# Head norms by a bit guess and three Newton steps on VectorE, and a new instruction order

## Chip, core and metric

One NeuronCore of a Trainium2 chip runs the whole kernel in one launch. The metric is the device time of that launch in microseconds (us); lower is better. TensorE (PE) does matrix products, VectorE (DVE) and ScalarE (ACT) do element work, GpSimd (POOL) does a little, and SyncE (SP) issues the transfers. The engines run side by side, each through its own list of instructions in a fixed order, and meet only at semaphores.

## What is computed

Eight sequences of 256 tokens with 128 features go through two layers. Layer 0 is a sparse latent attention and a mixture of experts, layer 1 is two attentions (a global one and one with a window of 32) and a small mixture. The change touches the head norm of layer 1:

```python
def qk_norm(x):
    return x * jax.lax.rsqrt(jnp.mean(x * x, axis=-1, keepdims=True) + EPS)      # EPS = 1e-6, 8 features

def global_latent_attn(x, wq, w_kv_down, w_k_up, w_v_up, wo):
    q = split_heads(x @ wq, H)                     # 16 heads
    latent = x @ w_kv_down
    k = split_heads(latent @ w_k_up, KVH)          # 4 heads
    v = split_heads(latent @ w_v_up, KVH)
    q, k = (rope(q, BASE_G), rope(k, BASE_G))
    q, k = (qk_norm(q), qk_norm(k))
    ...
x = x + global_latent_attn(rmsnorm(x, norm1_w), ...)
x = x + local_gqa_attn(rmsnorm(x, norm2_w), ...)    # the same head norm on q and k
```

## The kernel before

One sequence is one "row" r. Its work is cut into five stages, and each engine has a generator per stage that gives up control after every small piece: `early` (projections, index scores and the choice of the 32 best keys), `tile1` (queries of the second half of the row), `queries` (the sparse attention, 16 query steps u), `experts` (layer 0's mixture) and `later` (layer 1; `attention1(r, 0)` and `attention1(r, 1)`, then the small mixture). Three streams run at once: "q" holds the query stages, "e" the `tile1`, `experts` and `early` stages, "l" the `later` stages. `ORDER` has one string per engine; `run` reads it letter by letter and lets the named stream issue its next piece on that engine. So the order on every engine is written out by hand ahead of time. In the steady state row r's query steps run beside `experts(r-1)`, `early(r+1)` and `later(r-2)` or `later(r-1)`; one row takes 120.6 to 122.6 us. The attentions of rows 0 to 5 run beside the early stage of a row two later, those of rows 6 and 7 run in the drain at the end.

One attention of `later`, on its way to TensorE's first product: VectorE sums squares of the row (`ms`, L1478 to L1481), TensorE projects (L847), ScalarE copies the projection `pj` out with the row's scale (L1123). VectorE then squares it (L1484), sums over each head's 8 features into `ssh` (L1485, 128x40), copies v (L1487), and applies the rotation (L1491 twice, L1495). ScalarE meanwhile turns `ssh` into `rsh` = 1/sqrt with Ln (L1127) and Exp (L1130). VectorE multiplies (L1499), splits the product into three bf16 parts (L1500 to L1506) and spreads them (`q_terms` L446, `k_terms` L461), ScalarE spreads the first part (L1135, L1136), and TensorE's transposes (L863, L856) wait for both. VectorE copies their result to `qT` (L1515).

ScalarE evaluates Ln and Exp from different tables: between a Ln and the next Exp or Tanh, and back, an ACT_TABLE_LOAD stands in the program, put there from the order of ScalarE's instructions. Copy and Relu need none. Ln is also used in `early` (L1027, once a row) and in `soft_queries` (L991, twice a row); Exp is used in each query step (L1063), Tanh in the experts.

A query step u takes TensorE (`gather` L692, `scores0` L704 and L710, `turn_probs` L723 to L726, `values0` L739 and L742), VectorE (`got_rows` L1356, `top_scores` L1366, `norm_probs` L1373 and L1375) and ScalarE (`exp0` L1063, `probs_turned` L1073) in turn, and each waits for the one before.

VectorE's other work beside the attentions: ranking the keys of the next row (`rank_sum` L1263, `best_eight` L1273 to L1280), the queries (`low_queries` L1287, `near_queries` L1291 to L1294), the one-hot tables `hot_first`, `hot_low` and `hot_high` (L1334, L1344, L1346, made after a transfer that SP issues once the indices are there), and the layer norm (L1389, L1245 to L1255) whose result `x1` starts the experts on TensorE (L589, L781, L791).

In VectorE's chains `link` makes each instruction count up a semaphore and the next one wait for it.

Of the kernel before, what the change touches and what calls it, by code (L numbers as in the profile page):

```python
# [98 lines left out]
def layers(nc, x, consts, w, out, where):  # L99
    F, BF, U32 = mybir.dt.float32, mybir.dt.bfloat16, mybir.dt.uint32  # L100
    ACT, AX = mybir.ActivationFunctionType, mybir.AxisListType
    ctx = ExitStack()
    with ctx:
        def sb(name, shape, dt=F):
            return ctx.enter_context(nc.sbuf_tensor(name, shape, dt))
# [1493 lines left out]
        "eeeeeeeeqeeqqeqqqqqqqqqqqqqeqeqqqqeqqqqqeqqqeqqqqqqqeqqqqqeqqqeqqqqqqqeqeeqqqeqqeqqqqeqqqqqqqqqqqqqe"  # L1599
        "eqqeqqqeqeeqqqeqeqqqqeqeqqeeqqeeqqqeeqqeeqqeeqqqeeeeeeeqqqeqqlelqqqqqeqeeqqqqlqlqlqqqleqeeleqllelqqq"  # L1600
        "llqlqqqqlqleqqqlqqlqlqqqllqqeqeqlelleleeqqlqlqeqqlleeqqqeeqleqeqeqqqeeqqqqeeqleellqeeqqqleqqqqeleleq"
        "qqqqlelelqqleqqqqqqqqqqeqqeeqqqlelleeleqleqllqqlqeqqllqlqqlqqllqqlqlqlqqlqqqeqeqlelleleeqqlqlqeqqlle"
        "eqqqeeqleqeqeqqqeeqqqqeeqleellqeeqqqleqqqqeleleqqqqqlelelqqleqqqqqqqqqqeqqeeqqqlelleeleqleqllqqlqeqq"
        "llqlqqlqqllqqlqlqlqqlqqqeqeqlelleleeqqlqlqeqqlleeqqqeeqleqeqeqqqeeqqqqeeqleellqeeqqqleqqqqeleleqqqqq"
        "lelelqqleqqqqqqqqqqeqqeeqqqlelleeleqleqllqqlqeqqllqlqqlqqllqqlqlqlqqlqqqeqeqlelleleeqqlqlqeqqlleeqqq"
        "eeqleqeqeqqqeeqqqqeeqleellqeeqqqleqqqqeleleqqqqqlelelqqleqqqqqqqqqqeqqeeqqqlelleeleqleqllqqlqeqqllql"
        "qqlqqllqqlqlqlqqlqqqeqeqlelleleeqqlqlqeqqlleeqqqeeqleqeqeqqqeeqqqqeeqleellqeeqqqleqqqqeleleqqqqqlele"
        "lqqleqqqqqqqqqqeqqeeqqqlelleeleqleqllqqlqeqqllqlqqlqqllqqlqlqlqqlqqqeqeqlelleleeqqlqlqeqqlleeqqqeeql"
# [3 lines left out]
    "ACT": (
        "eeeeeeeeeeeqeeqqqqqqeeqqeeqeqqeqqeqqeeqqqeqqeqqeeqqeeqeeqeqqeqqqqqqqeeqeeeqqeqeqeeqqeeqqeqeqeeqeeqee"
        "qeeqeeqqelqeelqqlqeleqqeelqlqleeleelleqlllellqllqlqlqqqlqlqleeqlqleeelelqelqqlllqeeleqllleeqqeelleqe"
        "eqqeeqqeeeeqqqqlqlqllleqeqqeqqleqleeelqleeleelleqllelllqlqlqlllqlqqlqllqeeqlqleeelelqelqqlllqeeleqll"
        "leeqqeelleqeeqqeeqqeeeeqqqqlqlqllleqeqqeqqleqleeelqleeleelleqllelllqlqlqlllqlqqlqllqeeqlqleeelelqelq"
        "qlllqeeleqllleeqqeelleqeeqqeeqqeeeeqqqqlqlqllleqeqqeqqleqleeelqleeleelleqllelllqlqlqlllqlqqlqllqeeql"
        "qleeelelqelqqlllqeeleqllleeqqeelleqeeqqeeqqeeeeqqqqlqlqllleqeqqeqqleqleeelqleeleelleqllelllqlqlqlllq"
        "lqqlqllqeeqlqleeelelqelqqlllqeeleqllleeqqeelleqeeqqeeqqeeeeqqqqlqlqllleqeqqeqqleqleeelqleeleelleqlle"
        "lllqlqlqlllqlqqlqllqeeqlqleeelelqelqqlllqeeleqllleeqqeelleqeeqqeeqqeeeeqqqqlqlqlllqqqqqllqqlqlqlqqll"  # L1620
        "qllqlllllqllllqqqlqllleleeleleeleellelleelleeleelleellllllllllllllllllllllllllllllllllllllllllll"
    ),
    "DVE": (
        "eeeeeqqeeqeqeqeqeqeqeeeeeqeqqqeeqqqqqqqqeqeqqqqqqqeqqqeqqeqqqeeqeqqeeqeqqeqeqeeeeqeqqqeeqqqqeeqeqqee"
        "qeqqeeeeeeeeqqqeeeeqqqeeeqeqqeeeeeeelqqqeeqlllqqlqeqqleqleqqeeeqeqqeeeqeqqleqlqqellqeqellellqlqqlqel"
        "qeqeeqeqeeeeeqeqqeeeeeeeqqqeeqqqeeeleeqlqqeqeqellqleqeqellqllqeqqllqeqqlleqlleqqleleeeqeqqeeeqeqqlel"
        "qeqqlleqelqlellqlqqlqelqeqeeqeqeeeeeqeqqeeeeeeeqqqeeqqqeeeleeqlqqeqeqellqleqeqellqllqeqqllqeqqlleqll"
        "eqqleleeeqeqqeeeqeqqlelqeqqlleqelqlellqlqqlqelqeqeeqeqeeeeeqeqqeeeeeeeqqqeeqqqeeeleeqlqqeqeqellqleqe"
        "qellqllqeqqllqeqqlleqlleqqleleeeqeqqeeeqeqqlelqeqqlleqelqlellqlqqlqelqeqeeqeqeeeeeqeqqeeeeeeeqqqeeqq"
        "qeeeleeqlqqeqeqellqleqeqellqllqeqqllqeqqlleqlleqqleleeeqeqqeeeqeqqlelqeqqlleqelqlellqlqqlqelqeqeeqeq"  # L1630
        "eeeeeqeqqeeeeeeeqqqeeqqqeeeleeqlqqeqeqellqleqeqellqllqeqqllqeqqlleqlleqqleleeeqeqqeeeqeqqlelqeqqlleq"
        "elqlellqlqqlqelqeqeeqeqeeeeeqeqqeeeeeeeqqqeeqqqeeeleeqlqqeqeqellqleqeqellqlqlqqllqqqllqlqlqlqqqlqqqq"
        "qqqlqlllqlqllleeleeleeeeeleeeeeeeeeeeeleeleelleleeelllllllllllllllllllllllllllllllll"
    ),
# [59 lines left out]
```

## Time and profile before

| | |
|---|---|
| median of 3 runs | 1115.37 us (1106.64 to 1117.42) |
| the profiled execution | 1124.38 us, span 1122.6 us |
| busy: PE, DVE, ACT, POOL | 83%, 67%, 51%, 8% of the span |
| mean granted TensorE clock | 0.845 of full speed |
| chain that ended last: PE, DVE, ACT, issue | 59%, 19%, 10%, 8% of the span |

Busy shares are means over very different stretches, so the stretches of one steady row (459 to 580 us) and of the end (975 to 1123 us) say more than the table. "Granted clock" is TensorE's, in parts of its full speed. In a timeline or in the list of groups, the square bracket or the last column gives the idle time in front of an instruction and the engine whose instruction ended it.

### The profile page before, as it was taken

Reading aid. Unit: us, or ns where it says so; the run is one execution under the profiler, and the core shown is the slowest. Engines: PE = TensorE matmul, PEld = TensorE weight load, DVE = VectorE, ACT = ScalarE, POOL = GpSimd, SP = SyncE. Lnnn points to the kernel's source line nnn. Section 1 sums busy time; section 2 is a strip of 40 time slices with the busy share of each in tenths; the row PEclk is TensorE's granted clock in tenths of the full one; section 3 lists DMA queues with packets and bytes.
Section 4 is the critical chain, followed back from the end, with each engine's and each line's share of the span. In section 5 each row is a group of like instructions: output and inputs, shape, how many; then the busy total and the mean of one; then the engine's idle time right before and its main releaser. Section 6 shows DMA issues by size and latency. Waiting matters only on the chain.

```text
span 1122.6 us, 18451 instructions
## 1 busy us (share of the span) xinstructions
PE 928.3 (83%) x6280; PEld 577.9 (51%) x6280; DVE 757.0 (67%) x2756; ACT 570.5 (51%) x1448; POOL 91.2 (8%) x132
## 2 busy tenths in 40 slices
...
## 3 DMA queue, kind: packets, MB, share of 16 engines
...
q14 instruction: 43, 0.35, 0.1%
...
## 4 chain that ended last, share of the span: by engine, by line
PE 59%; DVE 19%; ACT 10%; issue 8%; DMA 1%; SPq 1%; POOL 0%; DVEq 0%; POOLq 0%; ACTq 0%
PE ps L692 6%; PE ps L791 5%; PE ps L811 5%; PE ps L792 4%; PE ps L605 4%; PE ps L704 3%; PE ps L903 3%; PE ps L739 2%; PE ps L710 2%; PE ps L726 2%; PE ps L856 2%; PE ps L892 2%; DVE rank_in L1263 2%; ACT pr L1159 2%; PE ps L885 2%
## 5 line engine op out<-in xcount | busy, mean ns | idle before, releaser
L1063 ACT ACTIVATE probs<-sc,neg_top 128x208 f32<-128x208 f32 (+1 forms) x128 | 56.7, 443 | 115.7 <-DVE neg_top L1366 114.6
L1159 ACT ACTIVATE pr<-ps 128x512 f32<-128x512 f32 x160 | 88.6, 594 | 36.3 <-PE ps L892 34.8
L1073 ACT ACTIVATE probsT<-ps 128x384 f32<-128x384 f32 x96 | 47.0, 489 | 103.0 <-PE ps L726 102.3
L1366 DVE CUSTOM_DVE_ANT_0 sc<-ps,cst 128x208 f32<-128x208 f32 (+1 forms) x128 | 43.9, 343 | 64.1 <-PE ps L710 48.2
L791 PE MATMUL ps<-xfT,w 128*128 128x256 f32 x224 | 75.2, 418 | 0.5 <-DVE hid L1423 0.4
L792 PE MATMUL ps<-xfT,w 128*128 128x256 f32 x224 | 69.8, 394 | 0.0
L1356 DVE TENSOR_TENSOR got<-ps,rank_turn 96x512 f32<-96x512 f32 x96 | 65.4, 681 | 5.0 <-PE ps L692 4.9
L1109 ACT ACTIVATE th<-ps 128x256 f32<-128x256 f32 x112 | 42.3, 383 | 50.9 <-PE ps L792 50.5
L1422 DVE SCALAR_TENSOR_TENSOR th<-th,ps 128x256 f32<-128x256 f32 x112 | 46.8, 417 | 31.2 <-ACT th L1109 30.6
L522 POOL TENSOR_TENSOR rstd<-var_e,cst 128x2 f32<-128x2 f32 x32 | 22.2, 694 | 556.2 <-DVE var_e L1251 556.2
L739 PE MATMUL ps<-probsT,lat_win 80*32 80x128 f32 (+1 forms) x256 | 57.2, 309 | 8.5 <-ACT probsT L1073 8.5
L811 PE MATMUL ps<-w,hid 128*128 128x128 f32 x448 | 63.9, 286 | 0.0
L704 PE MATMUL ps<-keysT,q_near 64*128 64x80 f32 (+1 forms) x256 | 63.3, 331 | 0.0
L692 PE MATMUL ps<-hot_low,k_split 128*96 128x512 bf16 x192 | 60.3, 427 | 0.0
L811 PEld LDWEIGHTS ps<-w,hid 128*128 128x128 f32 x448 | 54.1, 191 | 9.1 <-issue 8.1
L704 PEld LDWEIGHTS ps<-keysT,q_near 64*128 64x128 f32 x256 | 43.0, 208 | 19.4 <-issue 15.3
L791 PEld LDWEIGHTS ps<-xfT,w 128*128 128x128 f32 x224 | 38.9, 196 | 24.3 <-DVE hid L1423 18.6
L723 PE MATMUL ps<-cst,probs 128*128 128x128 f32 x96 | 31.3, 326 | 23.9 <-DVE probs L1375 23.9
L1423 DVE SCALAR_TENSOR_TENSOR hid<-th,ps 128x256 f32<-128x256 f32 x112 | 47.1, 421 | 3.8
L885 PE MATMUL ps<-qT,kT 64*128 64x512 bf16 x160 | 41.1, 436 | 9.7 <-ACT pr L1159 8.2
L739 PEld LDWEIGHTS ps<-probsT,lat_win 80*32 80x32 f32 (+1 forms) x256 | 19.1, 114 | 57.5 <-issue 45.6
L903 PE MATMUL ps<-pr,v 128*32 128x512 f32 x320 | 45.7, 638 | 2.7 <-ACT pr L1159 2.7
...
## 6 DMA issues: line engine op xcount, KB each, us to landing
...
hot_high<-idx_dram SPq DMA_DIRECT2D x8, 512.0 KB, 7.1
...
```

What stands on the lines that cost most here:

```text
L692: last = nc.tensor.matmul(ps[0:FE, GATH, :], k_split[0:rows, r % 2, k, kt, :], hot[0:rows, col:col + UQ * NR], start=(i == 0), stop=(i == ...
L704: last = nc.tensor.matmul(ps[:, SCO, 0:n], q_near[:, u, :], keysT[:, r % 2, ws(u):ws(u) + n], start=True, stop=True)
L739: last = nc.tensor.matmul(o, lat_win[0:n, r % 2, w, :], pt[0:n, 0, :], start=True, stop=(u < UF), skip_group_check=True)
L791: nc.tensor.matmul(bank[:, 0:S], w1[:, k, :], xfT[:], start=True, stop=True)
L792: nc.tensor.matmul(bank[:, S:2 * S], w2[:, k, :], xfT[:], start=True, stop=True).then_inc(up_ps.sem, 1)
L811: last = nc.tensor.matmul(ps[:, B0, t * D:(t + 1) * D], hid[:, b, t * P:(t + 1) * P], w3[:, b, :], start=(b == NGB and t == 0), stop=(b == ...
L885: last = nc.tensor.matmul(ps[:, C0 + k, :], kT[heads_rows(g), g // 2, kt * P:(kt + 1) * P], qT[heads_rows(g), g // 2, :, qt * P:(qt + 1) * ...
L903: last = nc.tensor.matmul(ps[32 * g:32 * g + 32, C2, :], v1[:, kt, g, :], pr[:, (KV * n + g) % PRS, :], start=(kt == 0 or a == 1), stop=(q ...
L1063: nc.scalar.activation(probs[:, u % 2, 0:n], sc[:, u % 2, 0:n], ACT.Exp, bias=neg_top[:, u % 2:u % 2 + 1], scale=-1.0, accum_out=total[:, ...
L1159: nc.scalar.activation(pr[:, i % PRS, :], ps[:, C0 + i % 2, :], ACT.Exp, scale=SCALE1)\
L1356: V.tensor_tensor(got[:, u % 2].rearrange("f k (q n) -> f (k q) n", n=NR), ps[0:FE, GATH, :].rearrange("f (q n) -> f q n", n=NR), rank_tur ...
L1423: V.scalar_tensor_tensor(hid[:, k, :], th[:, k % 2], 0.5, bank[:, S:2 * S], ALU.mult, ALU.mult).then_inc(hid_ok.sem, 1)
```

## The change

The two ScalarE instructions with their three signals (`mh_ok`, `ln_ok`, `rh_ok`) and the constant `eps` go. VectorE gets twelve linked instructions on 128x40 tiles in the piece that made `ssh` (call it HEAD): mean plus epsilon, a shift of the bit pattern by one, a subtraction from a constant that gives the first guess, and three Newton steps of three instructions each. The wait in front of L1499 goes.

```diff
+        msh = sb("msh", [P, NT, H1 + KV])
+        rsq = sb("rsq", [P, NT, H1 + KV])
+        rbits = sb("rbits", [P, NT, H1 + KV], I32)
...
-                act.wait_ge(mh_ok.sem, mh_ok.at(r, a + 1))
-                nc.scalar.activation(rsh[:].rearrange("p t h -> p (t h)"), ssh[:].rearrange("p t h -> p (t h)"), ACT.Ln,
-                                     bias=eps[:], scale=1.0 / HD).then_inc(ln_ok.sem, 1)
-                act.wait_ge(ln_ok.sem, ln_ok.at(r, a + 1))
-                nc.scalar.activation(rsh[:].rearrange("p t h -> p (t h)"), rsh[:].rearrange("p t h -> p (t h)"), ACT.Exp,
-                                     scale=-0.5).then_inc(rh_ok.sem, 1)
-                yield
...
                 link(V.tensor_tensor(ro[:, 0], pj[:, :, 0:NQK], pj[:, :, 0:NQK], ALU.mult))
-                V.reduce_sum(ssh[:], ro[:, 0].rearrange("p t (h d) -> p t h d", d=HD), axis=AX.X).then_inc(mh_ok.sem, 1)
-                dve.wait_ge(mh_ok.sem, mh_ok.at(r, a + 1))
+                link(V.reduce_sum(ssh[:], ro[:, 0].rearrange("p t (h d) -> p t h d", d=HD), axis=AX.X))
+                link(V.tensor_scalar(msh[:], ssh[:], 1.0 / HD, 1e-6, ALU.mult, ALU.add))
+                link(V.tensor_scalar(rbits[:], msh[:].bitcast(I32), 1, None, ALU.logical_shift_right))
+                link(V.tensor_scalar(rsh[:].bitcast(I32), rbits[:], -1.0, 1597463007.0, ALU.mult, ALU.add))
+                for _ in range(3):
+                    link(V.tensor_tensor(rsq[:], rsh[:], rsh[:], ALU.mult))
+                    link(V.scalar_tensor_tensor(rsq[:], rsq[:], -0.5, msh[:], ALU.mult, ALU.mult))
+                    link(V.scalar_tensor_tensor(rsh[:], rsq[:], 1.5, rsh[:], ALU.add, ALU.mult))
                 V.tensor_copy(v1[:, :, :, 0:HD], pj[:, :, 2 * NQK:NPJ].rearrange("p t (g d) -> p t g d", d=HD))
...
-                dve.wait_ge(rh_ok.sem, rh_ok.at(r, a + 1))
```

All of `ORDER` for PE, ACT and DVE is new; POOL's differs in one letter near the start and SP's is the same. Read letter by letter, VectorE's pieces of a steady row around the two attentions stand as follows (number = query step, a4 = early stage, the rest as named above; `rope` is L1491 and L1495, `scale` L1499 to L1503, `spread` L1505 to L461):

```
before, attention 0:  top10 k_rot norm10 got11 HEAD rope q_low top11 scale spread q_near norm11 got12 qT ksplit qT rank_sum
after,  attention 0:  top9 k_rot HEAD rope norm9 got10 scale spread top10 q_low norm10 got11 qT q_near top11 qT ksplit norm11 got12 rank_sum
before, attention 1:  best3 norm14 got15 x3 ms hot_first top15 q_low HEAD norm15 rope q_near scale spread pre qT x1 top0 qT norm0 hot_low seam top1 hot_high
after,  attention 1:  norm14 got15 x3 ms best3 hot_first q_low top15 HEAD rope scale norm15 spread q_near qT hot_low pre hot_high x1 top0 qT norm0 seam
```

In the drain, row 6's second attention stood before as `pre HEAD x1 rope scale spread`, and stands now as `HEAD rope scale spread pre x1`. On TensorE the attention's first transposes (L863) move ahead of the query turns they followed, by up to some pieces. On ScalarE the pair Ln, Exp of the head norms is gone and the other pieces are interleaved a little differently.

## Rows read from the trace of the kernel before

**Rows 1.** The page: busy time (share of the span) x instructions, and the chain by engine.
```profile
PE 928.3 (83%) x6280; PEld 577.9 (51%) x6280; DVE 757.0 (67%) x2756; ACT 570.5 (51%) x1448; POOL 91.2 (8%) x132
...
PE 59%; DVE 19%; ACT 10%; issue 8%; DMA 1%; SPq 1%; POOL 0%; DVEq 0%; POOLq 0%; ACTq 0%
```

**Rows 2.** Busy time by stretch: length, PE, PEld, DVE, ACT, POOL, clock, DMA share, GB/s.
```profile
459.00:469.00 10.00, 5.73 (x52) 3.37 (x51) 8.93 (x38) 9.88 (x26) 1.82 (x3) 0.80 0.01 2
...
489.00:499.00 10.00, 9.96 (x86) 6.08 (x85) 8.96 (x34) 2.73 (x8) 1.13 (x1) 1.00 0.15 46
499.00:509.00 10.00, 5.62 (x41) 4.50 (x40) 8.14 (x18) 8.28 (x24) 3.61 (x5) 0.68 0.36 114
...
539.00:549.00 10.00, 10.00 (x85) 6.83 (x85) 6.94 (x18) 2.85 (x8) 0.00 (x0) 1.00 0.01 2
```

**Rows 3.** Groups on ScalarE: line, operation, tiles, count | busy us, mean ns | idle before.
```profile
L1130 ACT ACT_TABLE_LOAD x16 | 20.5, 1283 | 0.3
L1127 ACT ACT_TABLE_LOAD x9 | 11.5, 1283 | 0.2
...
L1127 ACT ACTIVATE rsh<-ssh,eps 128x40 f32<-128x40 f32 x16 | 5.2, 328 | 0.1
...
L1130 ACT ACTIVATE rsh<-rsh 128x40 f32<-128x40 f32 x16 | 3.8, 236 | 0.2
```

**Rows 4.** Small operations on VectorE, each shape by itself.
```profile
L1263 DVE SCALAR_TENSOR_TENSOR rank_in<-relu_i,idx_w,rank_in 128x96 f32<-128x96 f32 x24 | 7.7, 319 | 0.8
...
L1409 DVE TENSOR_TENSOR gt<-lg 128x64 f32<-128x64 f32 x16 | 3.5, 218 | 0.0
...
L1562 DVE TENSOR_TENSOR egate_c<-egate_c,small_c 128x16 f32<-128x16 f32 x8 | 1.4, 175 | 0.3
```

**Rows 5.** Timeline of VectorE, attention 0: start us, length us, instruction, [idle <-releaser].
```profile
448.95 0.16 DVE L1573 TENSOR_TENSOR small_c<-small_c,egate_c 128x2 f32<-128x2 f32 x1
449.14 0.62 DVE L1576 SCALAR_TENSOR_TENSOR pre_c<-e,small_c,x 128x128 f32<-128x128 f32 x2
...
458.38 0.47 DVE L1484 TENSOR_TENSOR ro<-pj 128x320 f32<-128x320 f32 x1
...
460.44 0.49 DVE L1495 TENSOR_TENSOR ro<-ro 128x320 f32<-128x320 f32 x1
...
462.47 0.49 DVE L1499 TENSOR_TENSOR ro<-ro,rsh 128x320 f32<-128x320 f32 x1 [0.69 <-ACT rsh L1130]
...
468.79 0.56 DVE L1294 TENSOR_TENSOR q_near_t<-q_turn 128x256 f32<-128x256 f32 x1
...
476.71 0.32 DVE L1263 SCALAR_TENSOR_TENSOR rank_in<-relu_i,idx_w,cst 128x96 f32<-128x96 f32 x1 [3.30 <-ACT relu_i L1048]
```

**Rows 6.** Timeline of TensorE and of ScalarE at attention 0.
```profile
467.42 0.58 PE L863 MATMUL ps<-ident_b,k_terms 128*128 128x128 bf16 x4 [4.13 <-ACT k_terms L1136]
...
459.26 1.28 ACT L1127 ACT_TABLE_LOAD   x1
460.56 0.33 ACT L1127 ACTIVATE rsh<-ssh,eps 128x40 f32<-128x40 f32 x1
```

**Rows 7.** Timeline of VectorE at attention 1.
```profile
500.42 0.49 DVE L1484 TENSOR_TENSOR ro<-pj 128x320 f32<-128x320 f32 x1 [1.48 <-ACT pj L1123]
...
513.60 0.60 DVE L1255 TENSOR_SCALAR x<-pre,mv,rstd 128x128 f32<-128x128 f32 x2 [0.23 <-POOL rstd L522]
...
515.46 1.28 DVE L1344 TENSOR_SCALAR hot_low<-hot_low,cst 128x4096 bf16<-128x4096 bf16 x1
...
518.74 1.27 DVE L1346 TENSOR_SCALAR hot_high<-hot_high,cst 64x4096 bf16<-64x4096 bf16 x1
```

**Rows 8.** The page's list of transfers: what, count, KB each, us to landing.
```profile
hot_high<-idx_dram SPq DMA_DIRECT2D x8, 512.0 KB, 7.1
```

**Rows 9.** The chain that ended last, in order of time, at row 7's first attention.
```profile
1036.05 1.00 ACT pj L1123 x2
...
1040.34 0.50 DVE ro L1499
```

More of the change, by code:

```diff
@@ L99, in layers @@
 def layers(nc, x, consts, w, out, where):
-    F, BF, U32 = mybir.dt.float32, mybir.dt.bfloat16, mybir.dt.uint32
+    F, BF, U32, I32 = mybir.dt.float32, mybir.dt.bfloat16, mybir.dt.uint32, mybir.dt.int32
     ACT, AX = mybir.ActivationFunctionType, mybir.AxisListType
@@ L1598 @@
     "PE": (
[L1599 to L1608, printed above, removed]
@@ L1609 @@
-        "eqeqeqqqeeqqqqeeqleellqeeqqqleqqqqeleleqqqqqlelqlqlqqqqqqqqqqqqqqqqqlqqllqqlqqqlqqllqlqqllqlqqqlqllq"
-        "lqllqleeelelleeleeleleeleeleeleelleelleleleelellllllllllllllllllllllllllllllllllllll"
+        "eeeeeeeeqeeqqeqqqqqqqqqqqqqeqeeqqqqqqqqqeqqqeqqqqqqqeqqqqqeqqqeqqqqqqqeqeeqqqeqqeqqqqeqqqqqqqqqqqqee"
+        "eqeeeeqqqeeqqeeqeqqqeeqqqqeeqqeeqeqqqeqeeqqqqqeqeqqeqeqeqeqqelqqlqqqqeqeqqqeqqlqqlqqleqeleqleqqllelq"
+        "qllqlqqqllqqlqqqlqlelqlqqqqqlqeqleeleleeelqqleeleeleeqleeleelqeqqelelqqeqqqeqqqqleqeqqqqleqqqqqeqqel"
@@ new lines @@
+        "qqlleqelqqqqqqqqqqeeeqqqqqlqqllqqeleeqleqlellqqqllqlqqqqllqqlqqqlqlelqlqqqqqlqeeeqlleleeleqqlqeeleel"
+        "eeleeleelqeqqelelqqeqqqeqqqqleqeqqqqleqqqqqeqqelqqlleqelqqqqqqqqqqeeeqqqqqlqqllqqeleeqleqlellqqqllql"
+        "qqqqllqqlqqqlqlelqlqqqqqlqeeqelleleeleqqlqeeleeleeleeleelqeqqelelqqeqqqeqqqqleqeqqqqleqqqqqeqqelqqll"
+        "eqelqqqqqqqqqqeeeqqqqqlqqlqlqeleeqleqlellqqqllqlqqqqllqqlqqqlqlelqlqqqqqlqeqeleleleeelqqleeleeleeqle"
+        "eleelqeqqelelqqeqqqeqqqqleqeqqqqleqqqqqeqqelqqlleqelqqqqqqqqqqeeeqqqqqlqllqqqeleeqleqlellqqqllqlqqqq"
@@ L1611 @@
+        "llqqlqqqlqlelqlqqqqqlqeqleeleleeelqqleeleeleeqleeleelqeqqelelqqeqqqeqqqqleqeqqqqleqqqqqeqqelqqlleqel"
+        "qqqqqqqqqqeeeqqqqqlqqllqqeleeqleqlellqqqllqlqqqqllqqlqqqlqlelqlqqqqqlqeeeqlleleeleqqlqeeleeleeleelee"
+        "lqeqqelelqqeqqqeqqqqleqeqqqqleqqqqqeqqelqqllqqlqqqqqqqqqqqqqqlqllqqlqlqqllqlqqllqlqqqqllqlqqqlqlqqlq"
+        "qqlqqqllleleeeleeleeleeleeleeleelleleeleeleelellllllllllllllllllllllllllllllllllllll"
     ),
     "ACT": (
-        "eeeeeeeeeeeqeeqqqqqqeeqqeeqeqqeqqeqqeeqqqeqqeqqeeqqeeqeeqeqqeqqqqqqqeeqeeeqqeqeqeeqqeeqqeqeqeeqeeqee"
@@ L1614 @@
[L1614 to L1618, printed above, removed]
@@ new lines @@
+        "eeqqqqqlqqqqqlqlelleqqeqqlqeelqqeelqlqeelleelleqllelllqllqlqlqqqllqleeqlqqleeeeleqleelleqllqeelleele"
+        "elleeeeqeqeeqqqqqlqqqqqlqlelleqqeqqlqeelqqeelqlqeelleelleqllelllqllqlqlqqqllqleeqlqqleeeelqeleelleql"
+        "lqeelleeleelleeeeqeqeeqqqqqlqqqqqlqlelleqqeqqlqeeqlqeelqlqeelleelleqllelllqllqlqlqqqllqleeqlqqleeeel"
+        "qeleeellqqlleelleeleelleeeeqeqeeqqqqqlqqqqqlqlelleqqeqqlqeelqqeelqlqeelleelleqllelllqllqlqlqqqllqlee"
+        "qlqqleeeelqeleeellqqlleelleeleelleeeeqeqeeqqqqqlqqqqqlqlelleqqeqqlqeelqqeelqlqeelleelleqllelllqllqlq"
@@ L1627 @@
[L1627 to L1631, printed above, removed]
@@ L1632 @@
-        "elqlellqlqqlqelqeqeeqeqeeeeeqeqqeeeeeeeqqqeeqqqeeeleeqlqqeqeqellqleqeqellqlqlqqllqqqllqlqlqlqqqlqqqq"
-        "qqqlqlllqlqllleeleeleeeeeleeeeeeeeeeeeleeleelleleeelllllllllllllllllllllllllllllllll"
+        "eeeeeqqeeeqeqeeqeqeqeqeeeqeqqqeeqqqqqqqqeqeqqqqqqqeqqqeqqeqqqeeqeqqeeqeqqeeqeqeeeeqeqeqeeqeeqeqeeeeq"
+        "eqeeeqeqqeeqqeeqeeeqqqeeqqqeeqeqqeeqeqleqeqllqqllqeqqleqleqqeqeqeqeeeqeqqlelqeqlqleeeqlllqleleqeqqlq"
+        "eleeqeqeeeeeeeeeeeeeeleeqqelqeqqeqqqeeqqqlleqlqqeeqeqqllllqeqqllqellqqllqeqqleqleqqeeeqeqqeeqeqqlelq"
```

24 lines of the change are left out of this document (12 added, 12 removed).

## The prediction

> **What bounds the kernel now.** I read the page first: TensorE is busy 83% of the span and holds 59% of the chain that ended last, VectorE 67% and 19%, ScalarE 51% and 10% [rows 1]. That says TensorE is the bound on average, and an average hides where. So next the busy time by stretch over one steady row [rows 2]. For most of the 120 us of a row TensorE has no gap: at 539 to 549 it is busy 10.00 of 10 us, VectorE only 6.94. Nothing on another engine counts there, unless it becomes later than its cover. But twice a row TensorE starves: at 459 to 469 (5.73 of 10) and at 499 to 509 (5.62 of 10). These are the places where the two attentions of a row prepare their queries and keys, the places that the change touches. In the first both helpers are full, VectorE 8.93 and ScalarE 9.88; in the second VectorE has 8.14 and ScalarE 8.28. In between, at 489 to 499, VectorE is at 8.96 beside a full TensorE: it has no room for much more work. The timelines then show what ends the waits. At attention 0 (site A below) TensorE stands 4.13 us in front of L863, released by ScalarE's `k_terms`; ScalarE had gone through a table load of 1.28 and the Ln of 0.33 [rows 6] and the load and Exp that follow, and VectorE waited 0.69 in front of L1499 for them [rows 5]. At attention 1 (site B) VectorE is the one that works without a pause, from L1484 at 500.42 to the layer norm `x1` at 513.60, with 0.23 of idle in front of that [rows 7], and `x1` releases the experts. So the kernel is bound by TensorE for some 100 us of a row and by VectorE and ScalarE, each in its turn, for the rest.
>
> **What is taken away.** ScalarE loses 16 Ln (328 ns) and 16 Exp (236 ns), 5.2 and 3.8 us [rows 3]. It loses table loads too, but not all 25 that stand at these two lines (9 and 16, 1283 ns each [rows 3]). Where a Ln of the early stage or of the queries stood ahead, the load to Exp at L1130 served all later work as well; now a later query step carries it. Stepping through ScalarE's order letter by letter, before and after, gives 69 loads before, the number in the trace, and 51 after: 18 fewer, 18 x 1.283 = 23.1 us. Together ScalarE gets 32 us lighter, of 570.
>
> The Trainium skill prices this otherwise (page "ScalarE: Activation LUTs", section "What ACT_TABLE_LOAD costs"): a switch of table set is to cost some 2.66 us, the load and a drain behind it of about the same length. Here the load starts at 459.26 and the Ln behind it at 460.56 [rows 6], 1.30 later, so the trace does not show the drain. By the page, an estimate, 18 loads would be 48 us instead of 23.
>
> **What is added.** Twelve linked VectorE instructions on 40 elements, 16 times. The nearest rows: 16 elements take 175 ns, 64 take 218 [rows 4]; 40 lie midway, 197. Linked neighbours start 0.03 after the end of the one before: L1573 starts at 448.95, lasts 0.16, and L1576 starts at 449.14 [rows 5]. So 12 x 0.225 = 2.7 us per attention, 43 us in all. Bounds: as if all were 16 elements, 12 x 0.205 = 2.5; as if the six scalar_tensor_tensor cost what the 96-element one with a per-partition scalar does (319 [rows 4]) and the other six 218, 6 x 0.35 + 6 x 0.25 = 3.6. I take 2.7, as nothing here has a per-partition scalar. They stand in one piece, so no other stream's work can go between them: a query step that is ready behind HEAD waits for it all.
>
> **The latency of a head norm.** Alone, square, sum, v and rotation take 458.38 to 460.93, 2.55 us [rows 5]; with the twelve, 5.25 to L1499. Before, in the drain, L1499 stood 3.3 us behind the end of `pj` (1037.05 to 1040.34 [rows 9]), set by ScalarE, whose first load ran beside square and sum. So an attention with nothing beside it gets 5.25 - 3.3 = 2.0 us longer.
>
> **Site A, six rows** (rows 0 to 5). VectorE is in the chain before and behind ScalarE. Of the 2.7, 0.7 goes into the idle in front of L1499 [rows 5]; 2.0 are left. The new order puts two query steps' `norm` and `got` and one `top` into the block, work for TensorE in its 4.1 us of standing, but holds `norm9` behind HEAD and rotation, and `q_near`, on which the next row's index scores and so `rank_sum` (476.71 [rows 5]) hang, behind more pieces. I credit the filling with 1.2 and keep +0.8 per row. Bounds: -3.1 if ScalarE's 1.28 + 0.33 + 1.28 + 0.24 [rows 3] alone made the gap, +2.7 if all is in series.
>
> **Site B, six rows.** VectorE is the chain here, ScalarE's load beside it costs nothing before and saves nothing now. +2.7 for the steps. The order also moves `hot_low` and `hot_high` (1.28 and 1.27 [rows 7]) from behind `x1` to in front of it: +2.55. Off that: `best3` moves behind `x3` and fills most of the wait of 1.48 in front of L1484, -1.2, and `hot_high` fills the 0.23 in front of `x1`, -0.2. Behind `x1` the two tables no longer stand in the way of `seam` and the expert's first pieces, where TensorE is again nearly full; I give back 1.45, bounds 0 and 2.55. Sum +2.4 per row, bounds 0 and +3.9. The indices' transfer starts about a microsecond later with `best3`, but HEAD, rotation, `scale`, `spread`, `q_near` and `qT` lie between it and `hot_low`, over 13 us, and the longer transfer lands in 7.1 [rows 8]: no new wait.
>
> **The stretch in between and the rest of the row.** TensorE has no gap, ScalarE's relief is worth nothing, VectorE keeps its work. 0, bounds -1 and +1.
>
> **The drain.** Row 7's two attentions stand alone: 2 x 2.0 = +4.0. Row 6's second one is followed by `x1` of row 7, which is now behind HEAD, `scale` and `spread`; its transposes come earlier in exchange. +2.0 (0 to +5). Together +6. The start, rows 0 and 1 of the other streams, has a slightly new order and the same work: 0, bounds -3 and +3.
>
> **Sum.** 6 x (0.8 + 2.4) + 6 = 19 + 6 = +25 us. Against the profiled execution (1124.4, 0.8% above the median of 1115.4) that is 1149; against the median 1140, my forecast, 2.2% slower. About 1% (11 us) is what a measurement of this kernel can tell from no change.
>
> **Rivals.** (a) The new order absorbs the steps. VectorE has idle time even in the thick of it (3.30 in front of `rank_sum` [rows 5]), and the order was made over for all engines. Then the rows cost nothing and only the drain's latency stays: 1115 + 5 = 1120, the same. Against it: HEAD stands in one piece at just the two sites where VectorE is at 8.9 and 8.1 of 10 [rows 2].
>
> (b) Faster: ScalarE is the bound of site A. It is at 9.88 of 10 there [rows 2] and ends TensorE's wait. If its 3.1 us leave the gap of 4.13, each of six rows gains 3, and site B stays as it was since ScalarE's relief there lets the query step through: 1115 - 18 + 4 = 1101. It decides where the wait in front of L863 falls under some 1.5 us per row. For it the 9.88; against it that VectorE runs beside it at 8.93 and gets what ScalarE loses. The same page of the Trainium skill would make this rival stronger (48 us off ScalarE instead of 23); as the trace shows no drain, I don't raise its chance.
>
> (c) Much slower: both sites take the steps in series and nothing is given back behind `x1`; the starving stretches lengthen, and TensorE's granted clock, 0.80 and 0.68 there against 1.00 in the full stretches [rows 2], stays low for longer. 6 x (2.0 + 3.9 + 0.8 for the clock) + 6 = +46: 1161. That VectorE becomes the bound of the whole row is no part of it: with 43 us more it has 800 of 1140.
>
> **Chances.** Forecast 0.45, (a) 0.25, (b) 0.13, (c) 0.17. Faster by over 1% is (b), 0.13; within 1% is (a), 0.25; slower is the forecast and (c), 0.62. The forecast alone spans 1127 to 1152 (its site bounds taken half way). The range that leaves out two in ten starts between (b) and (a), 1108, and ends just under (c), 1158.
>
> **What would show it.** HEAD's twelve at 0.22 each, 2.7 from the end of L1485 to v's copy. 51 table loads, none at the head norms. L1499 without a wait. In a steady row (120.6 to 122.6 us before, as told with the kernel) a period of 124 to 126; TensorE's idle in front of L589 of `x1` or of the products behind it grown by 2 to 3 us at site B, and at site A a gap that is cut into two or three smaller ones of about the same sum. In the drain, `pj` to L1499 of 5.2. I am wrong if the period stays at 121 (then VectorE had room, rival a), if it falls (b), or if twelve small instructions take other than 2.5 to 3.6 us.

## The result and the profile after

| | before | after |
|---|---|---|
| median, us | 1115.5 (1106.6 to 1125.7, 6 runs) | 1151.5 (1149.1 to 1159.9, 6 runs) |
| ratio, 95% interval | 1 | 1.0332 [1.0291, 1.0373] |
| profiled execution: span, us | 1122.6 | 1147.5 |
| VectorE busy, us | 757.0 | 792.6 |
| ScalarE busy, us | 570.5 | 541.5 |
| TensorE busy, us | 928.3 | 924.8 |

The kernel got 3.3% slower: 36 us between the medians, 25 us between the two profiled spans. The two differ because the profiled execution of the kernel before was one of its slower ones, 0.8% above its median; this matters below.

The page of the kernel after, its busy line and its chain by engine, as in [rows 1]:

```profile
PE 924.8 (81%) x6280; PEld 572.6 (50%) x6280; DVE 792.6 (69%) x2947; ACT 541.5 (47%) x1398; POOL 93.9 (8%) x132
...
PE 55%; DVE 29%; ACT 7%; issue 7%; POOL 1%; SPq 1%; DVEq 0%; DMA 0%; POOLq 0%; ACTq 0%
```

VectorE's share of the chain went from 19 to 29%, ScalarE's from 10 to 7%. ScalarE's table loads, group by group (count | busy us, mean ns | idle before), where before two more lines had 25 [rows 3]:

```profile
L1062 ACT ACT_TABLE_LOAD x23 | 29.5, 1283 | 0.4
L990 ACT ACT_TABLE_LOAD x16 | 20.5, 1283 | 0.3
L1026 ACT ACT_TABLE_LOAD x8 | 10.3, 1283 | 0.1
```

With four single ones they are 51. Now VectorE's timeline at attention 0 of the same row as [rows 5] (start us, length us, instruction):

```profile
453.19 0.49 DVE L1475 TENSOR_TENSOR ro<-pj 128x320 f32<-128x320 f32 x1 [0.38 <-ACT pj L1122]
453.71 0.49 DVE L1476 TENSOR_REDUCE ssh<-ro 128x40 f32<-128x320 f32 x1
454.24 0.18 DVE L1477 TENSOR_SCALAR msh<-ssh 128x40 f32<-128x40 f32 x1
...
456.76 0.20 DVE L1483 SCALAR_TENSOR_TENSOR rsh<-rsq,rsh 128x40 f32<-128x40 f32 x1
456.99 0.20 DVE L1484 COPY v<-pj 128x64 f32<-128x64 f32 x1
...
458.55 0.16 DVE L1364 RECIPROCAL inv_total<-total 128x1 f32<-128x1 f32 x1
458.75 0.33 DVE L1366 TENSOR_SCALAR probs<-probs,inv_total 128x208 f32<-128x208 f32 x1
458.99 0.68 DVE L1347 TENSOR_TENSOR got<-ps,rank_turn 96x512 f32<-96x512 f32 x1
459.59 0.48 DVE L1495 TENSOR_TENSOR ro<-ro,rsh 128x320 f32<-128x320 f32 x1
```

The twelve instructions run from 454.24 to 456.99, 2.75 us, and the wait in front of the scaling is gone. A query step (`norm`, `got`) fills in ahead of the scaling.

To see where the time went I cut both traces at four marks on VectorE's timeline, the `x1` of rows 1 and 6 and the square of row 7's first attention, and split each piece as TensorE has it: idle, lost to the clock (in each 2 us stretch, busy time x (1 - granted clock)), and the rest, work at full clock.

| piece | before: length (idle / lost) | after | change | predicted |
|---|---|---|---|---|
| start to `x1` of row 1 | 271 (67 / 47) | 263 (72 / 30) | -8.4 | 0 + one row's 3.2 |
| five rows, to `x1` of row 6 | 608 (65 / 44) | 629 (75 / 58) | +20.9 | 5 x 3.2 = 16.0 |
| to row 7's first attention | 158 (18 / 15) | 166 (27 / 15) | +8.2 | +2.0 |
| to the end | 86 (44 / 17) | 90 (49 / 16) | +4.1 | +4.0 |

Work at full clock is the same in every piece within 3 us. In the five rows, idle grew by 10 us and the loss to the clock by 14. In the start, TensorE is idle 6 us longer, and the gain is all clock: 47 us lost before, against 23 to 39 in the kernel after and in the twelve kernels of the experiments. That fits the one profiled execution of before rather than the change, but it was not measured apart. So the profiled sum of +25 agrees with the prediction's +25 in part by luck; the medians say +36.

Row by row, means over rows 1 to 5, in us from mark to mark (square of attention 0, first `rank_in`, square of attention 1, `x1`, next square):

| | square 0 to rank | rank to square 1 | square 1 to `x1` | `x1` to next square 0 |
|---|---|---|---|---|
| before | 18.2 | 23.9 | 13.6 | 66.0 |
| after | 24.0 | 22.3 | 18.3 | 61.2 |

One query step of the next row comes later in the new order, in the block of attention 0: TensorE's work at full clock falls by 4.0 us in the last column (61.2 to 57.2) and grows by 4.0 in the first (10.1 to 14.1). What is left of the first column's +5.8 is 1.6 us less idle time and 3.4 more lost to the clock.

### The profile page after: what moved, and what is told of

Same layout as the page of the kernel before. It is cut to its first block, busy times and chain, and to the rows that moved or that the text cites. A ratio compares the mean times of both kernels' runs of the same rounds, so it can differ in the third digit from the quotient of the medians.

```text
span 1147.5 us, 18586 instructions
## 1 busy us (share of the span) xinstructions
PE 924.8 (81%) x6280; PEld 572.6 (50%) x6280; DVE 792.6 (69%) x2947; ACT 541.5 (47%) x1398; POOL 93.9 (8%) x132
## 4 chain that ended last, share of the span: by engine, by line
PE 55%; DVE 29%; ACT 7%; issue 7%; POOL 1%; SPq 1%; DVEq 0%; DMA 0%; POOLq 0%; ACTq 0%
PE ps L691 6%; PE ps L810 5%; PE ps L790 5%; PE ps L791 4%; PE ps L902 3%; PE ps L891 3%; PE ps L703 3%; PE ps L884 2%; PE ps L709 2%; PE ps L738 2%; PE ps L604 2%; DVE q_terms L445 2%; PE ps L725 2%; POOL rstd L521 1%; PE ps L944 1%
## 5 line engine op out<-in xcount | busy, mean ns | idle before, releaser
L722 PE MATMUL ps<-cst,probs 128*128 128x128 f32 x96 | 32.4, 338 | 69.9 <-DVE probs L1366 69.7
L1357 DVE CUSTOM_DVE_ANT_0 sc<-ps,cst 128x208 f32<-128x208 f32 (+1 forms) x128 | 43.7, 342 | 55.9 <-PE ps L709 46.1
L521 POOL TENSOR_TENSOR rstd<-var_e,cst 128x2 f32<-128x2 f32 x32 | 28.8, 900 | 495.0 <-DVE var_e L1242 495.0
L722 PEld LDWEIGHTS ps<-cst,probs 128*128 128x128 f32 x96 | 14.6, 152 | 85.6 <-DVE probs L1366 82.3
L790 PEld LDWEIGHTS ps<-xfT,w 128*128 128x128 f32 x224 | 39.3, 197 | 24.5 <-DVE hid L1414 16.7
L791 PEld LDWEIGHTS ps<-xfT,w 128*128 128x128 f32 x224 | 44.5, 199 | 6.6
```

What stands on the lines that cost most here:

```text
L790: nc.tensor.matmul(bank[:, 0:S], w1[:, k, :], xfT[:], start=True, stop=True)
L791: nc.tensor.matmul(bank[:, S:2 * S], w2[:, k, :], xfT[:], start=True, stop=True).then_inc(up_ps.sem, 1)
```

## The experiments

Ratios are to the kernel before, with 95% intervals. "Old order" is that of the kernel before, "new order" that of the changed kernel.

**1. The steps alone, in the old order.** The changed code, with the `ORDER` of before (the letters of the removed ScalarE piece taken out):

```diff
+ head norm by guess and three steps (as changed)
  ORDER = { ... of the kernel before ... }
```

> The twelve VectorE steps in the order of the kernel before (the piece with Ln and Exp is taken out of ScalarE's order, nothing else moves). My theory, that steps and order both cost: site A +2.0 per row (of 2.7 only the 0.7 of waiting in front of L1499 is hidden), site B +2.7, and +2.0 for each of three attentions of the drain: 6 x 4.7 + 6 = +34 us if all is in series, less up to 10 that ScalarE's relief gives back, so 1139 to 1149 us and hot tables where they were. Rival 'the new order alone costs, the steps are hidden': 1115 to 1121 us. Rival 'the steps cost and the new order wins something back': over 1151 us, slower than the changed kernel.

Measured: 1.0637 [1.0532, 1.0743], 1181.7 us, where 1139 to 1149 was my theory. Twice the loss of the real change, and above what steps in series explain: square 1 to `x1` is 15.9 (+2.3), but `x1` to the next square 0 is 69.8 (+3.8), where no step stands. Experiments 6 to 8 take this up.

**2. The new order alone,** with the logarithm and exponential:

```diff
+ ORDER = { ... of the changed kernel ... }
+ act: Ln, Exp at the head of the piece that spreads the queries
```

> Ln and Exp on ScalarE as before, in the new order of all engines; the pair stands at the head of the piece that spreads the queries, so VectorE waits for it after rope. My theory: the order moves 2.55 us of hot tables ahead of x1, of which about 1.1 is net loss, in six rows, and the drain's x1 behind the heads: +9 to +15 us, so 1124 to 1130, plus what the late place of the pair adds at site B, where a table load for the query step stands in front of it (up to 2 us per row): up to 1142. Rival 'the order is neutral, the steps are all of it': 1112 to 1119. Rival 'the order is all of it': about 1150.

Measured: 1.0662 [1.0547, 1.0776]. The new order is no use to the old norm, and 1142 as my upper end was far off. The kernel has 83 table loads, where the one before has 69. ScalarE's timeline in front of the spread of attention 1 shows why, four loads with hardly anything between:

```profile
511.43 1.28 ACT L991 ACT_TABLE_LOAD   x1
513.70 1.28 ACT L1063 ACT_TABLE_LOAD   x1
...
515.57 1.28 ACT L1127 ACT_TABLE_LOAD   x1
516.87 0.33 ACT L1127 ACTIVATE rsh<-ssh,eps 128x40 f32<-128x40 f32 x1
517.22 1.28 ACT L1130 ACT_TABLE_LOAD   x1
518.51 0.24 ACT L1130 ACTIVATE rsh<-rsh 128x40 f32<-128x40 f32 x1
```

Each half of the change costs 6%, both together 3%.

**3. The hot tables back behind `x1`,** in the new order (the number behind a name is the attention or the query step; `qnear` is q_near, and `dqT1_0` and `dqT1_1` are VectorE's two copies of attention 1's transposes to `qT`):

```diff
- scale1 ... qnear1 dqT1_0 hotlow pre hothigh x1
+ scale1 ... qnear1 dqT1_0 pre x1 top0 dqT1_1 norm0 hotlow hothigh
```

> The changed kernel with hot_low and hot_high moved behind x1, top and norm of query step 0 (about where they stood before). My theory: the 18.26 us from L1474 to x1 at site B fall to 16.0, and 1.1 of these 2.3 us per row (1.45 were given back behind x1) stay: 6 x 1.1 = 7 us less, 1145. Rival 'TensorE has cover for them behind x1, all is gained': 6 x 2.3 = 14 us less, 1138. Rival 'it makes no difference': 1151.

Measured: 1.0437 [1.0323, 1.0552]. Square 1 to `x1` falls by 2.0 as it should, but `x1` to the next square 0 grows by 3.1: from 4 to 12 us behind `x1`, TensorE is busy 6.0 to 6.5 of 8 us instead of 7.5 to 8.0. So the tables in front of `x1` give back at least what they cost; its interval touches that of the changed kernel, so a gain is likely, not shown.

**4. The query step's `norm` ahead of the steps,** at both sites:

```diff
- HEAD0 rope0 norm9 got10 scale0      HEAD1 rope1 scale1 norm15
+ norm9 got10 HEAD0 rope0 scale0      HEAD1 norm15 rope1 scale1
```

> The changed kernel with norm (and got at site A) of the query step moved ahead of HEAD at site A and between HEAD and rope at site B. In the changed kernel TensorE waits 69.7 us for norm_probs in front of L722, 23.9 before. Theory 'a query step held behind the one long piece is what costs': the wait falls to 35 to 45 us and the kernel to 1130 to 1140. Rival 'VectorE is in series there anyway, whatever goes first': the wait only moves to k_terms (L862) and x1, 1148 to 1154. A gain at site A and nothing at B would give about 1145.

Measured: 1.0576 [1.0471, 1.0682], slower, where 1130 to 1140 us was my theory. The wait in front of the query steps' product does fall, and another takes its place. From the page of this kernel (count | busy, mean ns | idle before, releaser); in the changed kernel the two waits are 69.7 and 7.8:

```profile
L722 PE MATMUL ps<-cst,probs 128*128 128x128 f32 x96 | 32.5, 339 | 42.6 <-DVE probs L1366 42.5
...
L738 PE MATMUL ps<-probsT,lat_win 80*32 80x128 f32 (+1 forms) x256 | 58.5, 315 | 38.6 <-ACT probsT L1072 38.5
```

**5. The price of the steps in the new order.** No norm at all (a constant in its place), and one Newton step of three (less exact norms):

```diff
- link(V.tensor_scalar(msh[:], ssh[:], 1.0 / HD, 1e-6, ALU.mult, ALU.add))   # and the eleven behind it
+ # n0: none of the twelve, rsh is 1;  s1: range(3) becomes range(1)
```

> The new order with no head norm at all (scale constant one, this part of the computation is left out). Theory 'the new order was laid for the twelve steps and is good with them': without them 12 x 2.8 + 4 x 2.8 = up to 45 us less if in series, 1106 to 1115. Rival 'the new order is a worse one by itself': 1125 or more, above the old order without a norm by over 15.

> The changed kernel with one Newton step instead of three (less exact; six small instructions fewer, 1.4 us per attention). Theory 'in series at twelve sites and three in the drain': 15 x 1.4 = 21 less, 1130. Rival 'covered until the last': under 8 less. Rival 'the clock amplifies': 30 or more less, and TensorE's time lost to a low clock falls with it.

Measured: 0.9864 [0.9778, 0.9951] and 1.0202 [1.0106, 1.0299]. By the ratios the twelve cost 1.0332 / 0.9864 = 4.7%, 52 us, which these intervals leave open by some 11 us either way; by the profiled spans (1110.9 and 1147.5) they cost 37. They take 2.75 us each time (timeline above), 16 times 44. So they cost about their own length, and that they cost more is not shown.

The split of the two traces says how. Over the whole span TensorE is idle for 192 us without the twelve and for 223 with them, and loses 115 and 120 to the clock: their price is idle time. In the five rows the idle time is 57 and 75, the loss to the clock 57 and 58, against 44 before. So the 14 us of clock that the five rows lost against before are there in the new order with no step at all; by these traces, one for each kernel, they belong to the order. The changed kernel and experiments 3, 5, 9 and 10, all in the new order, lose 53 to 64 there. In the old order the kernel before and experiments 7 and 8 lose 40 to 44, and experiments 1, 6 and 11, whose load to Exp stands elsewhere, as told below, 49 to 68.

Six of the twelve cost 3.4%, the other six 1.3%. With these intervals the unevenness is weak evidence, and the run with one Newton step lost 24 us to the clock in the stretch ahead of row 7's first attention, where the changed kernel lost 15.

**6. No norm in the old order,** and **7. the same with one small Exp.** Experiment 7 puts one Exp on 128x1 in attention 1 where the pair stood, so that the table load stands there again:

```diff
                 last.then_inc(pj_ok.sem, 1)
                 yield
+                if a == 1:
+                    nc.scalar.activation(spare[:], eps[:], ACT.Exp)
+                yield
```

> The order of the kernel before, with no head norm at all: the scale is a constant one, neither ScalarE's pair nor VectorE's steps run (this part of the computation is left out). It bounds what can be won by relieving ScalarE. Theory 'VectorE and ScalarE take turns at site A and VectorE alone at site B': site A loses 0.7 of waiting in front of the scale and the shorter ScalarE queue closes up to 3 us of TensorE's gap there, the drain 3 x 0.7: 6 x 1 to 6 x 3 + 2 = 8 to 20 us less, 1095 to 1107. Rival 'ScalarE was no bound anywhere': 1113 to 1116. Against the steps in the same order (1182) it gives the whole price of 12 small instructions, 16 times: in series without amplification it would be 34 to 43 us, so 1139 to 1148 here; the low numbers above need an amplifier of 2.

> Order of the kernel before, no head norm at all (the run n0_old_order, 1.0108 of before), plus one Exp on 128x1 on ScalarE in attention 1, at the place where the logarithm and the exponential stood. The computation leaves out the head norms. It puts the table load to Exp, which in n0_old_order stands at 511 us in front of exp0 and the copy of xfT behind x1, back to about 504 us where ScalarE waits anyway. Theory of the displaced load (each row loses 1.3 us behind x1, where TensorE stands and its clock is then granted at 0.50 to 0.57): ratio to before 0.985 to 0.995, that is 1105 +- 6, and x1 to the next attention's square back at 65 to 66 us. Rival, the loss comes from the shifted coupling of the streams and not from the load: ratio stays at 1.005 to 1.015.

Measured: 1.0108 [1.0021, 1.0195] without the Exp, 1129.7 us where 1095 to 1107 was my theory, and 0.9972 [0.9925, 1.0020] with it; the spans are 1124.0 and 1106.0. A kernel that computes less than before is slower than before, by an interval only just clear of 1, and one that computes a little more again is not. The two are 1.4% apart, with some 1.0% of uncertainty. ScalarE and TensorE of experiment 6, behind `x1` (at 510.02):

```profile
511.16 1.28 ACT L1062 ACT_TABLE_LOAD   x1
512.45 0.37 ACT L1062 ACTIVATE probs<-sc,neg_top 128x96 f32<-128x96 f32 x1
512.74 0.19 ACT L1062 ACTIVATION_READ_ACCUMULATOR probs<-sc,neg_top 128x1 f32 x1
512.83 0.36 ACT L1099 ACTIVATE xfT<-ps 128x256 f32<-128x256 f32 x1
...
513.24 0.61 PE L780 MATMUL ps<-wg,xfT 128*128 128x8 f32 x4 [1.41 <-ACT xfT L1099]
```

With the pair gone, the load to Exp falls to the next Exp in program order, which stands just behind `x1`, where TensorE waits for the copy `xfT` queued behind it.

**8. The steps in the old order with the same small Exp.** The edit of 7 on the kernel of 1.

> Order of the kernel before, head norms by the guess and three steps on VectorE (the run e1_steps_old_order, 1.0637), plus the same small Exp on ScalarE in attention 1 at the old place of the pair. One table load moves from behind x1 (520.25 us) to in front of the spread copies. Theory of the displaced load: about 6 x 3 us come back, ratio 1.040 to 1.050. Rival, the steps themselves on VectorE are the whole cost in the old order: ratio stays at 1.058 to 1.069.

Measured: 1.0400 [1.0325, 1.0475], 1152.8 us, against 1.0637 [1.0532, 1.0743]: one instruction of 0.20 us more, 29 us less. The load is back in front of the spread:

```profile
503.45 1.28 ACT L1128 ACT_TABLE_LOAD   x1
504.74 0.20 ACT L1128 ACTIVATE spare<-eps 128x1 f32<-128x1 f32 x1
504.96 1.12 ACT L1082 ACTIVATE headsT<-ps 32x128 f32<-32x128 f32 x4
```

Six loads at 1.3 us don't make 29. The rest is TensorE's clock: over the whole spans (1177.2 and 1149.1) TensorE is idle for 230 us in experiment 1 and for 229 here, and loses 139 and 109 to the clock. Busy time by stretch behind the same row's `x1` (columns as in [rows 2]), first experiment 1 (`x1` at 519.14), then this one (513.05):

```profile
524.00:532.00 8.00, 7.82 (x23) 3.50 (x21) 4.14 (x17) 3.94 (x11) 0.00 (x0) 0.50 0.00 0
532.00:540.00 8.00, 8.00 (x33) 3.69 (x33) 4.57 (x20) 3.17 (x9) 0.00 (x0) 0.73 0.00 0
```

```profile
517.00:525.00 8.00, 7.36 (x37) 2.96 (x36) 5.91 (x25) 5.39 (x16) 0.00 (x0) 0.89 0.00 0
525.00:533.00 8.00, 7.98 (x37) 5.14 (x35) 6.05 (x23) 4.12 (x12) 0.00 (x0) 1.00 0.00 0
```

23 matmuls in 8 us at the low level (0.50, 1.2 GHz), 37 at 0.89. From 4 to 12 us behind `x1`, mean over rows 1 to 6, the granted clock is 0.94 before, 0.50 in experiment 1, 0.94 here, 0.63 in experiment 6, 0.92 in 7. `x1` to the next square 0 takes 69.8 in experiment 1 and 65.1 here (rows 1 to 5). Ahead of these stretches TensorE has the same short waits in both (0.67, 0.20 and 0.43 in experiment 1; 0.66, 0.20 and 0.43 here), and one more in experiment 1. The expert's first product there, then here:

```profile
522.34 0.77 PE L780 MATMUL ps<-wg,xfT 128*128 128x8 f32 x4 [1.38 <-ACT xfT L1099]
...
514.82 0.61 PE L782 MATMUL ps<-wg,xfT 128*128 128x8 f32 x4
```

The wait of 1.38 is followed by the low level for more than 8 us at full activity.

The changed kernel does not have this fault, since its order puts a query step's Exp exactly there (timeline of ScalarE, kernel after):

```profile
500.27 1.28 ACT L1062 ACT_TABLE_LOAD   x1
501.56 0.47 ACT L1062 ACTIVATE probs<-sc,neg_top 128x208 f32<-128x208 f32 x1
501.94 0.19 ACT L1062 ACTIVATION_READ_ACCUMULATOR probs<-sc,neg_top 128x1 f32 x1
504.15 1.49 ACT L1127 ACTIVATE q_terms<-parts 128x96 bf16<-128x96 bf16 x8 [2.03 <-DVE parts L1496]
```

And the old order with one small Exp (1.0400) can't be told from the new order (1.0332). Against experiment 8 the changed kernel has less idle time in the five rows (75 for 85) and loses more to the clock (58 for 40): what the reordering is worth beyond that one load's place is not shown.

**9. The steps in attention 1 alone,** new order (attention 0 scales with what is left in the tile, so half of the norms is left out):

```diff
+ if a == 1:
      ... the twelve ...
```

> The changed kernel with the twelve instructions in attention 1 of each row alone; attention 0 multiplies with what is left in the tile, so half of the head norms is left out of the computation. Between the new order with no norms (0.9864) and the changed kernel (1.0332), 52 us apart. The prediction's working has the steps at site B (attention 1) in series with x1 and the experts, 2.7 us per row in six rows, and at site A 2.0 of 2.7 per row: B 16 + 2.7 x 2 for the lone ones = 22 of 43, so the ratio would be about 1.009 if the 52 us are shared evenly. If VectorE is the limit at B and TensorE or ScalarE at A, the ratio is 1.018 to 1.030; if A carries more, as its stretch from the square to rank_sum of 22.5 to 26.6 us against 18.2 before suggests, it is 0.990 to 1.003.

Measured: 1.0208 [1.0140, 1.0277]. By the ratios attention 1 costs 3.5% and attention 0 1.2%; by the spans (1111, 1127 and 1147.5 for none, half and all) 16 and 20 us. Both sites cost; which costs more stays open.

**10. `x1` of row 7 back in front,** new order, last stretch only: `x1` behind the steps and ahead of the rotation, and on ScalarE and TensorE the copy `xfT` and the first expert products ahead of the attention's transposes (HEAD1.6 is that of attention 1 of row 6, `x1.7` the layer norm of row 7, `spr` the spread):

```diff
- DVE: HEAD1.6 rope1.6 scale1.6 spr1.6 pre.7 dqT1_0.6 x1.7
+ DVE: pre.7 HEAD1.6 x1.7 rope1.6 scale1.6 spr1.6 dqT1_0.6
```

> The changed kernel with row 7's x1 back in front of the rotation of row 6's second attention on VectorE, and its copy and first expert products back in front of that attention's transposes, as in the order before. The stretch from x1 of row 6 to x1 of row 7 was 115.3 us against 103.6 before, and from x1 of row 7 to row 7's first attention 50.9 against 54.3. Theory, the held-back x1 makes the 8 us that this stretch is longer: ratio 1.026 to 1.030, the stretch from x1 of row 6 to row 7's first attention 160 to 162 us instead of 166. Rival, it is the two series of steps and one more query step behind attention 0, not the place of x1: ratio unchanged at 1.031 to 1.035, stretch 165 to 167.

Measured: 1.0461 [1.0368, 1.0555]; the stretch from `x1` of row 6 to row 7's first attention takes 172.0 instead of 166.2, and 5 of the 6 us are idle time of TensorE. Both expectations miss: the place of `x1` isn't the loss, and in this trace putting it back makes the stretch longer. The ratio's interval still touches that of the changed kernel.

**11. The norm on GpSimd,** old order, as one power on 128x40:

```diff
+ nc.gpsimd.tensor_tensor(rsh[:], msh[:], <-0.5>, ALU.pow)
```

> Order of before; VectorE makes mean plus epsilon (one instruction of 0.18), GpSimd raises it to the power -0.5 on 128x40, VectorE waits for it in front of the scale. GpSimd takes 0.69 us for 128x2 of the same. If 128x40 takes under 1.5 us it lies beside the rotation (1.4 us): all that n0_old_order wins less 16 x 0.2, 1098 to 1112. If it takes over 4 us, it is later than ScalarE's pair was: 1130 and more. In between, about 1115.

Measured: 1.0665 [1.0565, 1.0764]. The group on GpSimd:

```profile
L557 POOL TENSOR_TENSOR rsh<-msh,cst 128x40 f32<-128x40 f32 x16 | 110.6, 6912 | 54.3 <-DVE msh L1482 54.3
```

6.9 us, while VectorE waits 4.0 in front of the scaling. The same power on 128x2 takes 0.69. ScalarE's load to Exp stands 1.7 us behind `x1` here too, as nothing holds it in its old place, so a part of the 6.7% is that load's, and the price of GpSimd alone is not shown.

No kernel beat the one before while computing the norms.

## Why the prediction was right, and where it was not

The side was right (slower, 0.62) and the range held the time. The forecast, 1140, is 11.5 us short, and rival (c), 1161, is 9.5 us off on the other side, so the number alone does not decide between them. Of (c), "nothing is given back behind `x1`" is false (experiment 3); more loss to the clock is what came, but with the order and not with the steps (experiment 5).

Experiment 5 splits the five rows, with one profiled execution of each kernel: the steps cost 4.0 us a row, where I had charged 2.0 + 2.7 = 4.7, and the new order without them costs 0.1, where I had credited it with 1.5 on balance. The lower bound of 0 for site B does not follow from its own terms either: 2.7 + 2.55 - 1.2 - 0.2 - 2.55 is 1.3. Step by step:

- **Twelve instructions at 0.225, 2.7 us: right.** 2.75 in the row above; 0.18 for the three tensor_scalar, 0.20 for the nine others.
- **69 loads become 51: right.** ScalarE's busy time fell by 29.0, predicted 32.
- **A lone head norm takes 5.25: right** (5.36), and so is the end of the kernel, +4.1 for +4.0.
- **Site B: the terms up to `x1` right in sum, one wrong in kind.** Square 1 to `x1` grew by 4.7 for 2.7 + 2.55 - 0.2 = 5.05, and the stretch ahead of it shrank by 1.6 for 1.2. But `hot_high` did not fill the idle of 0.23 in front of `x1`: that is 0.60 now. The timelines of VectorE and GpSimd:

```profile
511.12 1.83 DVE L1335 TENSOR_SCALAR hot_low<-hot_low,cst 128x4096 bf16<-128x4096 bf16 x1
...
514.30 1.27 DVE L1337 TENSOR_SCALAR hot_high<-hot_high,cst 64x4096 bf16<-64x4096 bf16 x1
516.17 0.60 DVE L1246 TENSOR_SCALAR x<-pre,mv,rstd 128x128 f32<-128x128 f32 x2 [0.60 <-POOL rstd L521]
```

```profile
510.39 1.47 POOL L528 TENSOR_TENSOR q_far_t<-q_turn_f 128x256 f32<-128x256 f32 x2
514.47 1.67 POOL L521 TENSOR_TENSOR rstd<-var_e,cst 128x2 f32<-128x2 f32 x1 [2.61 <-DVE var_e L1242]
```

  `hot_low` takes 1.83 instead of 1.28 beside a GpSimd instruction, and `rstd` 1.67 instead of 0.70 beside `hot_high`. With both tables behind `x1` (experiment 3) they are 1.28 and 0.70 again.
- **"I give back 1.45" behind `x1`: mis-sized.** By experiment 3 the tables in front of `x1` cost nothing on balance (2.0 in front of it against 3.1 behind it). The term of +1.1 net should have been 0 or less.
- **Site A, +0.8: the steps right, the credit of 1.2 for the filling wrong, and the clock left out.** The five rows grew by 4.2 each instead of 3.2. From square 0 to `rank_in` experiment 5 takes 21.9 without the steps and the changed kernel 24.0, so the steps add 2.1 for the 2.0 left. Without them the new order does take 2.8 us of idle time out of this stretch (4.8 to 2.0), but it puts 3.0 of lost clock in (3.3 to 6.3). The clock stood only in rival (c), at 0.8 a row; it made 14 of the 21 us, 2.8 a row. The same stretch behind attention 0 (square to `rank_in`) takes 22.5 in three of the five rows and 26.0 to 26.6 in two, with the same instructions in the same order. TensorE in a slow row, then in a fast one:

```profile
343.24 1.51 PE L691 MATMUL ps<-hot_high,k_split 64*96 64x512 bf16 x3
344.68 1.92 PE L604 MATMUL ps<-cst,q_near_t 128*64 128x128 f32 x8
...
470.16 1.04 PE L604 MATMUL ps<-cst,q_near_t 128*64 128x128 f32 x8
```

```profile
342.00:350.00 8.00, 8.00 (x29) 4.04 (x29) 4.41 (x13) 4.85 (x9) 2.02 (x4) 0.51 0.01 2
...
469.00:477.00 8.00, 8.00 (x67) 4.90 (x69) 5.84 (x18) 7.63 (x16) 2.25 (x4) 1.00 0.01 2
```

  Busy 8.00 of 8 in both, at 0.51 and at 1.00.
- **The stretch before the last row, +2.0: the step that failed.** It is +8.2. I charged one lone latency and looked for the loss at the late `x1`; experiment 10 refutes that. The stretch has the steps of two attentions and little other work to cover them: without the steps (experiment 5) it takes 159.4, so 6.8 of the 8.2 are the steps', 5.4 of that as idle time of TensorE. In the old order with steps (experiment 8) row 6's attention 0 to attention 1 takes 50.4 us, against 37.1 without (experiment 7), for 2.75 us of steps. Its busy time by stretch there, then that of the kernel before:

```profile
955.00:960.00 5.00, 2.72 (x19) 1.75 (x17) 4.51 (x19) 2.48 (x13) 0.00 (x0) 0.50 0.00 2
...
970.00:975.00 5.00, 5.00 (x20) 1.72 (x18) 0.97 (x5) 1.65 (x4) 0.00 (x0) 0.50 0.00 0
...
985.00:990.00 5.00, 5.00 (x25) 1.56 (x24) 0.69 (x1) 1.09 (x2) 0.00 (x0) 0.52 0.00 0
```

```profile
954.00:959.00 5.00, 5.00 (x40) 2.59 (x40) 2.85 (x7) 2.91 (x8) 0.00 (x0) 0.74 0.00 0
959.00:964.00 5.00, 5.00 (x40) 2.33 (x38) 1.55 (x5) 3.53 (x9) 0.00 (x0) 1.00 0.01 2
```

  A gap while VectorE is full with the steps, and the clock stays at 0.50 to the end of the stretch. In the changed kernel the same cut is 43.7 for 37.2: +2.7 of idle time, some +1.5 of clock, and +2.2 of work, as a query step comes later there too.
- **"ScalarE's load beside it costs nothing before and saves nothing now" (site B): right for this order, unpriced otherwise.** I noted that a later query step carries the load and did not ask which. In the old order it is the one just behind `x1`, and that costs 2.4% of before or 26 us by the ratios (experiments 1 and 8), 1.4% without the steps (6 and 7).
- **Rival (b), ScalarE as the bound of site A: false.** Experiment 7 has neither ScalarE's pair nor any step and is 0.3% faster than before, 0.75% at the far end of its interval, 0.9972 [0.9925, 1.0020]. Its stretch from square 0 to `rank_in` is 17.3 for 18.2, 0.9 less where this rival wanted 3. The Trainium skill (page "ScalarE: Activation LUTs", section "What ACT_TABLE_LOAD costs") has a drain of about a load's length behind each load, by which the relief would have been 48 us, an estimate. The loads above are followed by their Exp 1.29 later (503.45 to 504.74), so the trace doesn't show the drain.
- **Rival (a), the new order absorbs the steps: false in size.** By the ratios they cost 52 us in it (experiment 5) and 1.0400 / 0.9972 = 4.3%, 48 us, in the old one, each give or take some 10; by the spans 37 and 43. Their own length is 44. In the old order too it is idle time: 187 us in experiment 7 and 229 in experiment 8, with 113 and 109 lost to the clock.

Not settled: the first 263 us (the clock of one execution, or the new order), the split between the two sites, why the new order meets the low level more often in the five rows, and why the level stays low for so long in some of them.
